# A two-layer decoder on eight cores: small GpSimd steps, a shorter bias split, one transfer for the penalties

### What does this kernel compute?

```python
def fp4_quant_dequant(x):                      # blocks of 16
    xb = x.reshape(shape[:-1] + (shape[-1] // BLOCK, BLOCK))
    scale = jnp.maximum(jnp.max(jnp.abs(xb), axis=-1, keepdims=True) / 6.0, 1e-12)
    xn = xb / scale
    idx = jnp.searchsorted(_MID, jnp.abs(xn))
    return (_GRID[idx] * jnp.sign(xn) * scale).reshape(shape)
...
# x is 64 x 128 tokens x 128 features, ctx 64 x 120 x 128
x = x + state_space(layernorm(x))              # FFT convolution; gelu gates
x = x + cross_attention(layernorm(x), ctx, mask)   # 16 heads of 8, softmax
x = x + low_rank_ffn(layernorm(x))             # rank 32, 512 hidden
x = x + self_attention(layernorm(x))
x = x + linear_attention(layernorm(x), ctx)    # elu features, a second layernorm of its output
x = x + fp4_ffn(layernorm(x))                  # 352 hidden; fp4_quant_dequant on x, the hidden and the weights
```

### What was edited?

The norm guards (28) and the block scales (15) are computed by GpSimd. The four bias rows are split into bf16 parts in two VectorE steps of 128 rows instead of five steps of one row, three transfers and a fill; the parts are read as the high halves of float32. VectorE writes the penalties to one room, and a transfer copies it to the other three. The wait for the constant of the sine stands ahead of the exponential before it. All five lists have new orders.

```diff
-    def guard(self, dve, g):
-        dve.mark(dve.eng.tensor_scalar(self.ve[:, g, :], self.mv[:, g, :, 1], EPS, None, ALU.add),
-                 self.name, "moments", g)
+    def guard(self, pool, g, dve):
+        pool.eng.wait_ge(*dve.done(self.name, "variance", g))
+        pool.mark(pool.eng.tensor_scalar(self.ve[:, g, :], self.mv[:, g, :, 1], EPS, None, ALU.add),
+                  self.name, "guarded", g)
...
-        dve.mark(dve.eng.tensor_scalar(self.of(self.sc, i, x), self.of(self.am, i, x), SIXTH, 1e-12, ALU.mult, ALU.max),
-                 self.name, "scale", i)
+        pool.tensor_scalar(self.of(self.sc, i, x), self.of(self.am, i, x), SIXTH, 1e-12, ALU.mult,
+                           ALU.max).then_inc(self.scale_made, 1)
...
+def high(ap):
+    return ap.bitcast(BF16).rearrange("p (n h) -> p n h", h=2)[:, :, 1]
...
             def split_biases(k):
                 if k == 0:
-                    dve.memset(ones[:], 1.0)
-                    step = dve.tensor_copy(part[:, 0, :], both)
+                    own.mark(dve.scalar_tensor_tensor(rest[:], high(both), w["peel"][:, 0:1], both, ALU.mult, ALU.add),
+                             "biases")
                 else:
-                        step = dve.tensor_copy(part[:, k // 2, :], rest[:])
-                        step = dve.tensor_tensor(rest[:], both if k == 1 else rest[:], part[:, k // 2, :], ALU.subtract)
+                    dve.scalar_tensor_tensor(parts[:], high(rest[:]), w["peel"][:, 1:2], rest[:], ALU.mult,
+                                             ALU.add).then_inc(biases_split, 1)
...
-            def pen_room(r):
+            def pen_room():
-                dve.tensor_copy(bias_pen[:, r], penT[:].unsqueeze(1).broadcast_to([P, NH, P])).then_inc(pen_spread, 1)
+                dve.tensor_copy(bias_pen[:, 0], penT[:].unsqueeze(1).broadcast_to([P, NH, P])).then_inc(pen_spread, 1)
...
+            def copy_rooms():
+                sp.wait_ge(pen_spread, 1)
+                first = bias_pen[:, 0].rearrange("p h q -> p (h q)")
+                sp.dma_start(bias_pen[:, 1:ROOMS].rearrange("p r h q -> p r (h q)"),
+                             first.unsqueeze(1).broadcast_to([P, ROOMS - 1, NH * P])).then_inc(rooms_copied, 16)
...
             def place_shifts(g, b):
                 if j == 0:
-                    sp.wait_ge(pen_spread, ROOMS)
+                    sp.wait_ge(rooms_copied, 16)
...
             def magnitudes():
+                act.wait_ge(half_set, 3)
...
             def cosines():
-                act.wait_ge(half_set, 3)
                 act.wait_ge(*own.done("phases", PHASES - 1))
                 act.activation(cs[:], ph[:], ACT.Sin, bias=half_pi[:, 0:1], scale=-1.0).then_inc(cosine, 1)
```

More of the change, by code:

```diff
@@ L70 @@
[L70 to L89, removed]
-    "vector": """
[L91 to L128, removed]
@@ new lines @@
+        inverse.1@1 mixes.0@2 mixes.1@4 keys.0@5 finals.0@3 keys.1@7 turn0.2@6 finals.1@1 spectra.2@0 any_rows@2
+        spectra.3@4 pen_turn@3 turn1.0@5 turn0.3@1 gates.2@6 queries.0@0 rank_product@2 peaks.00@5310
+        inverse.2@6 peaks.01@2457 mixes.2@3 turn1.1@6 inverse.3@1 queries.1@0 finals.2@2 gates.3@3 mixes.3@4
+        peaks.10@6157 peaks.11@0243 turn_shifts.0@6 finals.3@1 turn1.2@5 values.0@6 values.1@7 queries.2@1
+        values.2@0 values.3@5 scores.00@6274 peaks.20@0513 peaks.21@6274 turn_shifts.1@0 weigh.00@5 turn1.3@1
@@ new lines @@
+        scores.01@3062 queries.3@7 turn_raw.00@1 kv_rows.0@4 peaks.30@5307 scores.10@6142 turn_on.00@5
+        weigh.01@3 turn_shifts.2@0 peaks.31@7615 scores.11@3042 weigh.10@7 turn_raw.01@6 kv_rows.1@1
+        scores.20@3075 turn_shifts.3@1 turn_raw.10@4 weigh.11@2 turn_on.01@6 scores.21@3401 turn_on.10@6
+        turn_raw.11@2 project.0@7 weigh.20@5 turn_on.11@3 scores.30@4672 weigh.21@3 scores.31@5014 weigh.30@6
+        turn_raw.20@7 turn_raw.21@2 project.1@3 turn2.0@5 turn_raw.30@0 turn_on.20@1 turn_on.21@6 weigh.31@7
@@ new lines @@
+        project.2@2 turn_on.30@4 turn_raw.31@3 ffn_hidden.0@1560 turn_on.31@7 turn2.1@2 kv_sums.0@3 project.3@1
+        ffn_hidden.1@5472 turn2.2@6 lows.0@0 lows.1@1 ffn_out.0@5 ffn_hidden.2@4726 turn2.3@0 ffn_out.1@3
+        lows.2@1 ffn_hidden.3@5472 ffn_out.2@6 turn3.0@0 kv_sums.1@3 turn3.1@1 turn_weight.0@5 features.0@4
+        lows.3@7 features.1@6 feature_rows.0@0 ffn_out.3@2 energies.0@1 energies.1@5 kv_rows.2@3 turn_e.0@4
+        feature_rows.1@7 turn3.2@2 self_out.0@6 features.2@1 turn_e.1@0 turn3.3@5 energies.2@4 features.3@7
@@ new lines @@
+        feature_rows.2@2 self_out.1@6 energies.3@1 turn_weight.1@0 turn_e.2@5 turn4.0@3 kv_sums.2@7
+        lin_queries.0@4 self_out.2@6 kv_rows.3@2 turn_e.3@5 feature_rows.3@3 numerators.0@1 turn4.1@7
+        lin_queries.1@4 turn_weight.2@6 self_out.3@5 lin_out.0@7 kv_sums.3@2 turn4.2@3 lin_queries.2@4
+        numerators.1@1 lin_out.1@5 turn4.3@2 turn_weight.3@3 turn_weight.4@4 turn_weight.5@7 turn_weight.6@1
+        lin_queries.3@2 numerators.2@2 numerators.3@0 turn_weight.7@6 turn_weight.8@3 lin_out.2@4 lin_out.3@7
@@ new lines @@
+        turn5.0@1 gate_up.00@52 gate_up.01@63 turn5.1@4 gate_up.10@01 turn5.2@7 gate_up.11@25 gate_up.20@36
+        gate_up.21@40 turn_hidden.00@1 turn5.3@7 gate_up.30@25 gate_up.31@36 turn_hidden.01@7 down.0@0
+        turn_hidden.10@4 turn_hidden.11@1 turn_hidden.20@2 down.1@5 turn_hidden.21@7 down.2@3 turn_hidden.30@6
+        turn_hidden.31@4 down.3@1""",
+    "vector": """
+        phases.0 phases.1 exponents phases.2 state_weights phases.3 phases.4 phases.5 phases.6 phases.7 stats0.0
+        moments0.0 oscillations shift0.0 stats0.1 moments0.1 shift0.1 stats0.2 products.0 y_cos.0 products.1
+        y_cos.1 split_biases.0 stats0.3 moments0.2 moments0.3 split_biases.1 masks.0 shift0.2 gating.0 masks.1
+        gating.1 masks.2 add0.0 stats1.0 moments1.0 shift0.3 masks.3 masks.4 add0.1 shift1.0 products.2 any_copy
+        w_peaks.0 w_peaks.1 pen_copy stats1.1 query_bias.0 y_cos.2 moments1.1 w_inverses.0 w_inverses.1
+        products.3 peak.000 peak.001 peak.002 shift1.1 y_cos.3 peak.003 peak.010 peak.011 gating.2 peak.012
+        peak.013 query_bias.1 add0.2 stats1.2 shifts.0 moments1.2 w_peaks.2 shift_rests.0 pen_room gating.3
+        shift1.2 peak.100 peak.101 peak.102 peak.103 add0.3 peak.110 peak.111 peak.112 stats1.3 moments1.3
+        w_inverses.2 query_bias.2 peak.113 shifts.1 shift_rests.1 shift1.3 peak.200 peak.201 peak.202 peak.203
+        peak.210 peak.211 peak.212 peak.213 invert_sums.00 query_bias.3 normalize.00 query_own.20 w_adding.0
+        shifts.2 w_adding.1 shift_rests.2 peak.300 peak.301 peak.302 query_own.21 peak.303 peak.310 peak.311
+        peak.312 w_taking.0 w_taking.1 key_features.0 peak.313 query_own.22 query_own.23 shifts.3 query_own.30
+        shift_rests.3 w_adding.2 invert_sums.01 query_own.31 query_own.32 query_own.33 w_taking.2 normalize.01
+        invert_sums.10 normalize.10 invert_sums.11 add1.0 normalize.11 key_features.1 stats2.0 moments2.0
+        apply2.0 invert_sums.20 invert_sums.21 normalize.20 normalize.21 add1.1 stats2.1 moments2.1
+        invert_sums.30 normalize.30 add1.2 invert_sums.31 apply2.1 normalize.31 stats2.2 moments2.2 add1.3
+        apply2.2 stats2.3 moments2.3 apply2.3 add2.0 stats3.0 moments3.0 shift3.0 add2.1 stats3.1 moments3.1
+        shift3.1 add2.2 stats3.2 moments3.2 shift3.2 add2.3 stats3.3 moments3.3 energy_max.0 energy_max.1
+        shift3.3 invert.0 self_add.0 stats4.0 moments4.0 energy_max.2 shift4.0 invert.1 self_add.1 invert.2
+        key_features.2 stats4.1 energy_max.3 moments4.1 shift4.1 self_add.2 query_features.0 invert.3 stats4.2
+        moments4.2 reciprocals.0 shift4.2 key_features.3 ratios.0 self_add.3 query_features.1 stats4.3 stats4b.0
+        moments4.3 moments4b.0 reciprocals.1 centre.0 shift4.3 ratios.1 query_features.2 lin_add.0 stats4b.1
+        stats5.0 moments4b.1 moments5.0 reciprocals.2 query_features.3 shift5.0 centre.1 ratios.2 lin_add.1
+        x_peaks.0 stats5.1 stats4b.2 x_inverses.0 moments5.1 moments4b.2 reciprocals.3 centre.2 x_adding.0
+        ratios.3 lin_add.2 x_taking.0 shift5.1 stats5.2 moments5.2 x_peaks.1 stats4b.3 shift5.2 x_inverses.1
+        moments4b.3 centre.3 x_peaks.2 x_adding.1 lin_add.3 x_taking.1 x_inverses.2 stats5.3 gating5.00
+        h_peaks.00 x_adding.2 moments5.3 h_inverses.00 gating5.01 h_peaks.01 x_taking.2 h_adding.00 shift5.3
+        gating5.10 h_taking.00 h_peaks.10 x_peaks.3 h_inverses.01 h_inverses.10 x_inverses.3 gating5.11
+        h_adding.01 h_peaks.11 h_taking.01 x_adding.3 x_taking.3 h_adding.10 h_inverses.11 gating5.20 h_peaks.20
+        h_taking.10 gating5.21 h_inverses.20 h_adding.11 h_peaks.21 h_taking.11 h_adding.20 h_inverses.21
+        h_taking.20 gating5.30 h_peaks.30 gating5.31 h_adding.21 h_inverses.30 h_peaks.31 h_taking.21
+        h_inverses.31 h_adding.30 h_taking.30 h_adding.31 h_unscaling.30 h_taking.31 h_unscaling.31 down_add.0
```

(111 more changed lines are left out.)

82 lines of the change are left out of this document (20 added, 62 removed).

### What does the profiler show before the change?

The page is one execution under the profiler, slowest core; times in us unless marked ns, Lnnn a source line. Parts: engine busy times, 40 slices in busy tenths (PEclk is TensorE's granted clock), DMA queues, the critical chain, the costliest instruction groups (busy, mean ns, idle before and its releaser), DMA issues.

```text
span 165.6 us, 3213 instructions; the slowest of 8 cores (165.2 to 165.6 us)
## 1 busy us (share of the span) xinstructions
PE 138.9 (84%) x1016; PEld 91.2 (55%) x1016; DVE 127.0 (77%) x431; ACT 112.4 (68%) x295; POOL 62.5 (38%) x101
## 2 busy tenths in 40 slices
PE   0087997999999999999999999988867288849973
PEld 0076763574734544555588688876645144426862
DVE  1629999999989677507284755468999999999991
ACT  3454889577784754685888799999757385636441
POOL 6115667501160000003833611134262546757920
PEclk9999999999999999999999999999999957995999
DMA  4998000000000000000000000000000000000003
GB/s 86 274 257 291 11 2 4 4 0 1 4 4 3 1 4 4 6 4 0 4 0 0 4 2 0 0 4 2 0 0 0 0 0 4 2 0 0 2 0 127
DMA packets 3024, 4.60 MB, mean 28 GB/s; under 512 B 1024, under 2 KB 2208, under 8 KB 3008
## 3 DMA queue, kind: packets, MB, share of 16 engines
q1 hardware_dynamic: 3008, 4.40, 9.4%
HBM read 3.80 MB, written 0.52 MB: 26 GB/s over the span
## 4 chain that ended last, share of the span: by engine, by line
PE 62%; DVE 21%; ACT 6%; POOL 4%; issue 4%; DMA 2%; POOLq 1%; DVEq 0%; ACTq 0%
PE bank L803 5%; PE bank L626 5%; PE bank L641 5%; PE bank L622 5%; PE bank L686 4%; PE bank L602 4%; PE bank L494 4%; PE bank L598 4%; DVE wide L1065 3%; PE bank L477 3%; DVE n_st L246 2%; POOL k_own L330 2%; PE bank L486 2%; PE bank L748 2%; DVE bias_pen L326 2%
## 5 line engine op out<-in xcount | busy, mean ns | idle before, releaser
L262 POOL TENSOR_TENSOR n_rs<-n_ve,neg_half 128x2 f32<-128x2 f32 x28 | 20.2, 726 | 72.0 <-DVE n_ve L257 68.2
L1271 ACT ACTIVATE probs<-bank 120x512 f32<-120x512 f32 x32 | 17.5, 607 | 10.9 <-PE bank L626 10.9
L990 DVE TENSOR_REDUCE nm<-bank 128x4 f32<-128x480 f32 x32 | 19.3, 647 | 2.6 <-PE bank L602 2.6
L272 ACT ACTIVATE xn<-x,n_nb,n_rs 128x128 f32<-128x128 f32 x40 | 17.7, 498 | 3.0 <-DVE n_nb L266 2.8
L803 PE MATMUL bank<-guT,xT 128*128 128x352 f32 x32 | 14.3, 600 | 1.9 <-ACT xT L1196 1.9
L1196 ACT COPY xT<-bank 128x256 f32<-128x256 f32 x24 | 8.9, 376 | 8.4 <-PE bank L477 8.3
L246 DVE BATCH_NORM_STATS2 n_st<-x 128x6 f32<-128x128 f32 x48 | 11.4, 279 | 0.3
L803 PEld LDWEIGHTS bank<-guT,xT 128*128 128x128 f32 x32 | 7.5, 250 | 6.4 <-issue 3.0
L626 PE MATMUL bank<-q_own,kT 32*128 32x512 f32 x64 | 9.1, 640 | 0.0
L1426 POOL TENSOR_TENSOR x<-x,all_rows 128x256 f32<-128x256 f32 x12 | 8.9, 757 | 0.2 <-DVE xn L279 0.2
L641 PEld LDWEIGHTS bank<-probs,vbd 120*32 120x32 f32 x256 | 6.5, 109 | 4.1 <-issue 2.5
(11 more groups left out here) (214 smaller groups left out, 388.5 us busy)
## 6 DMA issues: line engine op xcount, KB each, us to landing
all_late<-in_all_late SPq DMA_DIRECT2D x1, 755.0 KB, 9.8
all_rows<-in_all_rows SPq DMA_DIRECT2D x1, 576.0 KB, 7.3
all_early<-in_all_early SPq DMA_DIRECT2D x1, 515.5 KB, 6.2
x<-in_x SPq DMA_DIRECT2D x4, 128.0 KB, 5.1
ctx<-in_ctxT SPq DMA_DIRECT2D x1, 512.0 KB, 9.1
out<-x SPq DMA_DIRECT2D x4, 128.0 KB, 2.1
...
```

Source lines behind the costliest of these rows:

```text
L262: pool.tensor_tensor(self.rs[:, g, :], self.ve[:, g, :], self.half[:], ALU.pow).then_inc(self.rstd_ready, 1)
L272: last = act.activation(out[:, b, :], x[:, b, :], ACT.Identity, bias=self.nb[:, g, b:b + 1], scale=self.rs[:, g, b:b + 1])
L990: dve.tensor_reduce(nm[:, g, b, HPG * i:HPG * (i + 1)], banks.of["peak", u][:, 0:HPG * LC].rearrange("p (h k) -> p h k", h=HPG), AX.X, ALU ...
L1271: act.activation(probs[:, j % 2, 4 * i:4 * i + 4, :].rearrange("p h q -> p (h q)"), banks.of["score", u][0:LC, :], ACT.Exp, scale=float(HD ...
```

### How long did it take before?

| stretch, us | TensorE busy | VectorE busy | ScalarE busy | GpSimd busy | granted clock |
|---|---|---|---|---|---|
| 0 to 26 | 15.74 | 18.08 | 15.92 | 12.08 | 1.00 |
| 26 to 44 | 17.33 | 17.98 | 13.28 | 5.96 | 1.00 |
| 44 to 86 | 41.62 | 27.18 | 28.08 | 9.66 | 1.00 |
| 86 to 114 | 26.91 | 17.02 | 26.18 | 7.73 | 1.00 |
| 114 to 132 | 11.31 | 18.00 | 12.22 | 8.23 | 1.00 |
| 132 to 146 | 12.19 | 13.29 | 9.19 | 8.90 | 0.76 |
| 146 to 160 | 11.25 | 13.38 | 6.49 | 9.88 | 0.88 |

### What was predicted before the run?

VectorE was taken to bound the kernel to 26 us and from 114 to 160 us, TensorE between. Gains of 1.2 + 1.0 + 1.8 less 1.5 made 2.5 us: 165.1 us, range 162.4 to 167.5 us.

### Faster or slower?

Change in run time: +4.9%.

The kernel after took 176.06 us, median of four runs (174.99 to 177.9), beside 167.55 us before: a ratio of 1.0487, interval 1.0447 to 1.0526, 8.5 us slower. The profiled execution took 177.9 us, the longest of the four: on two of its cores, 2 and 4, part of the input landed late (VectorE waited 2.5 and 2.8 us for `x`, beside 0.4 us on core 6). Some executions of any kernel here come out some per cent longer, with one core or one die behind the others; leaving them out moves no median in this text by more than 0.2 us, but for one kernel, where it is said.

What follows compares the result with a forecast made beforehand.

Steps and rivals of the forecast that it cites:

- The copy, forecast as a wait of 1.5 us: At the first scores: shifts are placed only behind the 6 to 9 us copy, so TensorE waits 1.5 us.
- The end, forecast to gain 1.8 us: After 110 us: 14 guards and 12 scales leave VectorE, at most 4.8 us; less handovers to GpSimd, 1.8 us gained.
- That VectorE paces the end because it is busy 44.67 of 46 us: From 114 to 160 us VectorE was taken as the limit, so relieving it there should gain time.
- The start, forecast to gain 1.2 us by the sine and 1.0 us up to 26 us: Sine's 1.28 us runs earlier and two statistics leave the chain: 1.2 us; VectorE loses work between 15 and 26 us: 1.0 us.
- The strongest way to a slower kernel: Copy of 9 us or more, first scores wait 5 us, GpSimd handovers eat the end's gain: 170.4 us; slower given 0.14.

### Why was the prediction wrong?

The forecast was 165.1 us, 2.5 us faster; the kernel got 8.5 us slower, to 176.06 us, outside the range and on the other side.

**The main cause.** Three parts of the change make it slower. The largest is the transfer that copies the penalties to three rooms, as the change times it: with VectorE writing all four rooms again and all else as in the change, the kernel took 172.12 us for 176.06 us, so it costs 3.9 us. The second is the guards and scales on GpSimd: in the orders of before, with the split and the sine's wait of the change, the kernel took 170.0 us with them on GpSimd (169.83 and 170.14 us; two further executions, with one late core each, took 172.4 and 172.5 us) and 167.53 us with them on VectorE. That is 2.5 us, 2.6 us by the end of the last product (165.09 for 162.45 us) and 3.0 us by the median core. The third is the new orders, which stand around this placement: with guards and scales on GpSimd and the rooms by VectorE, they took 172.12 us where the old orders took 170.0 us, 2.1 us more, 1.1 us of it already at the first scores (44.58 for 43.45 us). From before to after the steps are -0.0 (split and sine, 167.53 against 167.55), +2.5, +2.1 and +3.9, and the sum is 8.5 us by construction. The copy was measured in the new orders alone; what it costs in the old ones was not run.

**The copy, forecast as a wait of 1.5 us.** The mechanism was right and the size off; this term of the sum was mis-sized, by 2.4 us. The transfer was fairly forecast: 7.2 us for 6 to 9 us, and a start at 36.1 us for 35 us on a core whose input was in time. TensorE nevertheless waited 3.8 us. Behind the copy came the issue (0.6 us) and the landing (1.75 us) of the shifts, so the first score product began at 45.99 us on that core, 2.2 us later than before. TensorE had reached that point earlier than before, at 42.2 us, so the gain of the start was spent on waiting. And it went on at the lower clock: on that core the granted clock was 0.50 from 46 to 49 us, where the same stretch of work ran at 1.00 without the copy; on a second core two groups of products took 3.6 us for the 2.0 us that they take at 1.00. So a forecast wait must be priced with the slow stretch behind it.

**Where the copy stood in the lists.** On the core whose input was in time the penalties were ready at 24.7 us, and VectorE wrote the one room from 35.4 us, because that step stands behind the first group's 8 peaks in its list. With VectorE writing all rooms the first was written from 26.7 us. A copy issued from there would have landed near 35 us, an estimate from its 7.3 us, before the shifts were ready at 38.5 us. So it is shown that the copy costs 3.9 us where it stands, and not that such a copy must cost anything.

**The end, forecast to gain 1.8 us.** This step failed in sign. It counted what leaves VectorE after 110 us and allowed a little for handovers (the trace has 11 guards there and not 14, so that what leaves is 4.2 us at most and not 4.8 us). But VectorE's work there is a loop with GpSimd: peaks, scale, inverse on VectorE, scaling on GpSimd, rounding on VectorE, unscaling on GpSimd. Where a scale moves, its time goes up (a hidden scale from 177 ns to 360 ns in the old orders and 417 ns in the new), it queues behind operations of 0.8 to 1.1 us, and a trip VectorE, GpSimd, VectorE is put between two steps that had followed each other. GpSimd was busy 9.88 us of the 14 us from 146 to 160 us before; with guards and scales on it in the old orders it was busy 11.42 us of the same 14, and the last product ended 2.6 us later. On the chain that ended last GpSimd holds 5.5 us behind 132 us before, 13.8 us with guards and scales on it in the old orders, and 19.9 us in the kernel after (slowest cores). That GpSimd's last operations stood on the chain was read, and the price drawn from it was too small. The Trainium skill, GPSIMD Engine Reference, in its opening text, calls this engine the wrong choice for ordinary elementwise arithmetic, with VectorE roughly twice as fast; the hidden scale bears it out (2.0 to 2.4 times), the guard less (252 for 190 ns).

**That VectorE paces the end because it is busy 44.67 of 46 us.** This reading is what the sum rested on. It holds for the stretch from 114 to 132 us; from 133.9 to 144.8 us the chain of the kernel before runs almost wholly through TensorE's products for gate and up. And a busy share does not say what a shorter VectorE is worth: in the kernel after VectorE's busy time fell by 8.2 us and the time rose.

**The start, forecast to gain 1.2 us by the sine and 1.0 us up to 26 us.** The chain of waits to 26 us was read as VectorE's; from 8 to 20.3 us it runs through TensorE for 9.0 of 12.3 us. The gain by the sine was right in mechanism and size: the table load moved from 5.96 to 4.41 us, and the first product began at 6.63 us for 8.04 us. When the first shifts were turned, near 38 us, the kernel after was still 1.6 us ahead (38.22 for 39.83 us), of the 2.2 us forecast, and the wait for the copy took all of it. In the old orders it was worth nothing at the end: with the sine and the split in the orders of before, 1.3 us at the first product were 0.3 us at the first scores and the time was the same (ratio 0.9986, interval 0.9956 to 1.0017). What took it back there isn't settled. One visible part is that VectorE, being earlier, waits 1.1 to 2.5 us for loads of `x` on the eight cores, where in the kernel before it waits 0 to 1.4 us. A gain at the head must be carried to the next thing that does not depend on it, here the loads.

**The strongest way to a slower kernel**, as forecast, named two of the three causes, the copy and the handovers, and gave 170.4 us. It wanted a copy of 9 us or more and a wait of 5 us; the copy took 7.2 us and the wait was 3.8 to 4.0 us, so the loss came without its condition. It also took the end's gain to be eaten up, where it turned into a loss, and kept 2.2 us of gain at the start that did not last. Its mechanisms deserved far more than 0.14.

**The orders, forecast at nothing.** The prediction gave the new orders no term and no reason. Next to guards and scales on GpSimd they cost 2.1 us (172.12 for 170.0 us). With guards, scales and rooms all on VectorE they took 176.66 us and the old ones 167.53 us, with the same instructions: 9 us, where the guards and scales had been put straight behind their producers in lists made for another placement. Why that fares so badly was not traced.
